# Layer 0 of a graph network: the denominators' matmul with one column of ones as weights in place of 128

### What does this kernel compute?

```python
h = node_states @ kernel
e_feat = jnp.concatenate([h[src], h[dst]], axis=-1)
logits = leaky_relu((e_feat @ kernel_attention)[:, 0], 0.2)
scores = jnp.exp(jnp.clip(logits, -2.0, 2.0))
denom = segment_sum(scores, src)
out = segment_sum(h[dst] * (scores / denom[src])[:, None], src)
# x = layernorm(x + out); layer 1: messages along the edges, summed by node
```

### What does the change do?

The weights of the denominators' matmul become one column of the ones, and its result one row of PSUM. VectorE still adds 128 rows, so the banks' denominators are cleared once before the first set, and TensorE's first sums wait for that.

```diff
@@ VectorE, ahead of the first set
             dve.wait_ge(u_stored, 16 * NODE_STEPS)
+            for q in range(2):
+                last = nc.vector.memset(ps_agg[:, q, 1, 0:WIN0], 0.0)
+            last.then_inc(signs_ready, 1)
+            dve.wait_ge(signs_ready, 4)
             dve.wait_ge(pool_set, 3)
@@ TensorE, sums(n)
                 q, j = n % 2, n % SLOTS
+                if n == 0:
+                    pe.wait_ge(signs_ready, 4)
                 pe.wait_ge(share_ready, n + 1)
...
                 for t in range(UNIT):
-                    last = nc.tensor.matmul(ps_agg[:, q, 1, 0:WIN0], ones[:], share[q][:, t, :], start=t == 0, stop=t == UNIT - 1)
+                    last = nc.tensor.matmul(ps_agg[0:1, q, 1, 0:WIN0], ones[:, 0:1], share[q][:, t, :], start=t == 0, stop=t == UNIT - 1)
                 last.then_inc(summed, 1)
```

### Where does the old version spend its time?

How to read it: one execution, slowest core, us unless ns; L and a number is a source line. 1 busy time by engine, 2 the same in 40 slices (tenths; PEclk the granted TensorE clock), 3 DMA queues, 4 the chain that set the end, 5 groups by cost and what they waited for, 6 DMA issues and landing times. The chain is left out here.

```text
span 8883.9 us, 118001 instructions
## 1 busy us (share of the span) xinstructions
PE 6433.8 (72%) x32272; PEld 5425.0 (61%) x32272; DVE 3670.6 (41%) x10458; ACT 2013.1 (23%) x5246; POOL 6398.1 (72%) x6503
## 2 busy tenths in 40 slices
PE   3567676676666667777776778877778777788776
PEld 1466666666666666666765556655656565566564
DVE  8554444544355444333333333333333333333334
ACT  1222222222222223333331111111111111111112
POOL 1677777777777777766765777777777777777774
PEclk7555555555555555555557888888888888888887
DMA  3232233323223223233332222222222222222223
GB/s 90 46 58 59 59 59 57 59 59 58 59 57 59 58 59 61 65 71 74 73 69 72 79 79 79 78 79 79 79 78 79 78 80 78 79 78 79 78 80 94
DMA packets 463591, 624.36 MB, mean 70 GB/s; under 512 B 229122, under 2 KB 305544, under 8 KB 462742
## 3 DMA queue, kind: packets, MB, share of 16 engines
q0 software_dynamic: 206848, 429.00, 21.1%
q1 hardware_dynamic: 218074, 172.14, 8.0%
q10 hardware_dynamic: 38332, 19.47, 0.8%
HBM read 594.22 MB, written 25.90 MB: 70 GB/s over the span
## 5 line engine op out<-in xcount | busy, mean ns | idle before, releaser
L396 POOL DMA_INDIRECT at_rows_all<-hv,dst_i x3232 | 3284.3, 1016 | 1352.6 <-issue 897.6
L1272 POOL DMA_INDIRECT co_h_src<-h,co_src_i x3232 | 3059.0, 946 | 1044.5 <-issue 950.7
L719 PE MATMUL at_ps_agg<-at_shares_uw,at_rows_all 128*128 128x80 f32 x6464 | 1570.6, 423 | 1307.2 <-DVE at_shares_uw L514 1306.7
L719 PEld LDWEIGHTS at_ps_agg<-at_shares_uw,at_rows_all 128*128 128x128 f32 x6464 | 1411.3, 322 | 1463.7 <-DVE at_shares_uw L514 1448.9
L1328 DVE TENSOR_TENSOR co_msg<-co_ps_f,co_h_src 128x512 f32<-128x512 f32 x808 | 558.7, 691 | 2652.6 <-issue 1511.7
L822 ACT ACTIVATE at_work<-at_shares_uw,at_rows_all 128x80 f32<-128x80 f32 x3232 | 902.6, 350 | 3151.1 <-DMA at_rows_all<-hv,dst_i 2898.0
L1377 PE MATMUL co_ps_agg<-co_share,co_msg 128*128 128x64 f32 x6464 | 972.2, 299 | 859.9 <-DVE co_msg L1328 859.3
L721 PE MATMUL at_ps_agg<-at_shares_uw,at_ones 128*128 128x80 f32 x6464 | 1499.5, 411 | 0.0
L1377 PEld LDWEIGHTS co_ps_agg<-co_share,co_msg 128*128 128x128 f32 x6464 | 884.2, 212 | 968.0 <-DVE co_msg L1328 564.2
L1362 PEld LDWEIGHTS co_ps_f<-co_w_sb,co_hid 128*128 128x128 f32 x6464 | 1190.3, 230 | 423.4 <-issue 361.5
L721 PEld LDWEIGHTS at_ps_agg<-at_shares_uw,at_ones 128*128 128x128 f32 x6464 | 1429.0, 323 | 0.0
(11 more groups left out here) (149 smaller groups left out, 2416.2 us busy)
## 6 DMA issues: line engine op xcount, KB each, us to landing
co_at<-in_attr SPq DMA_DIRECT2D x404, 256.0 KB
at_rows_all<-hv,dst_i POOLq DMA_INDIRECT x3232
co_h_src<-h,co_src_i POOLq DMA_INDIRECT x3232
at_shares_uw<-u_d SPq DMA_DIRECT2D x808, 40.0 KB, 2.9
hv<-at_work ACTq DMA_DIRECT2D x14, 458.5 KB, 5.6
at_rows_all<-in_xT SPq DMA_DIRECT2D x14, 448.0 KB, 4.6
at_keys<-in_x SPq DMA_DIRECT2D x14, 448.0 KB, 3.8
x<-at_sign_row ACTq DMA_DIRECT2D x14, 448.0 KB, 3.1
```

The source lines that it names most:

```text
L396: pool.indirect_dma_start(rows[j][:, t, :], None, hv[:, :], bass.IndirectOffsetOnAxis(e["dst_i"][:, n * UNIT + t:n * UNIT + t + 1], 0)).th ...
L719: nc.tensor.matmul(ps_agg[:, q, 0, 0:WIN0], rows[j][:, t, 0:D], share[q][:, t, :], start=t == 0, stop=t == UNIT - 1)
L1272: pool.indirect_dma_start(h_src[q][:, t, :], None, h1[:, :], bass.IndirectOffsetOnAxis(src_i[q][:, t:t + 1], 0)).then_inc(gathered[2 * q + ...
```

### How fast was the old version?

| | |
|---|---|
| median of 3 runs | 8886.43 us (8884.58 to 8888.67) |
| profiled execution | 8885.63 us, span 8883.9 us |
| mean granted TensorE clock | 0.684 of full speed |
| busy over the span | PE 72%, PE weight loads 61%, DVE 41%, ACT 23%, GpSimd 72% |
| L719 matmuls, loads (6464 passes) | 1570.6 us, 1411.3 us |
| L721 matmuls, loads (6464 passes) | 1499.5 us, 1429.0 us |
| granted clock, 350 to 500 us | 0.50 |
| granted clock, 4800 to 6000 us | 0.86 |

### What was expected?

GpSimd's gathers pace layer 0; updates add waits on sums later. Three blocks at 0.9 us over twelve updates give 32 us; the tail adds a microsecond, the clears take about one; taken as 30 us: 8856 us, range 8836 to 8880.

### What happened to the run time?

The edit hardly moved the run time (-0.35%).

The changed kernel takes 8857.74 us (median of 6 runs, 8849.69 to 8864.70) beside 8888.22 us for the kernel before on the same chip (median of 6, 8884.58 to 8894.36). The ratio is 0.9965 with a 95% interval of 0.9952 to 0.9978: about 30 us, or 0.35%, faster. The profiled execution took 8854.22 us, its span 8852.5 us.

A forecast was written before the change was run, and what follows sets the result against it.

The forecast's parts named there:

- GpSimd's gathers pace layer 0, and TensorE hands its slots back long before they are wanted: Layer 0: gathers of 1.016 us, about 5.3 us a set of four; 70 waits on sums, 22.5 us, are ordinary gaps.
- Three blocks of sums an update lie on the chain of waits: Last chunk, from about 3630 us: sums ahead of h1's product, those freeing the first wait, those behind the transposes; 2.7 us an update.
- 0.9 us is saved a block: Block of ones around updates: 1.71 us falls to about 0.65 us, saving 0.9 us; twelve updates give 32 us.
- Chunks 0 to 2 bring nothing: First three chunks: TensorE returns slots long before they are wanted, so a shorter block of ones should bring nothing.
- VectorE's adds may stretch gathers and cost 73 us: Moved adds lengthen a gather by 0.27 us in every third of 808 sets: 73 us, near 8930 us; slower had 0.07.

### Why was the prediction right, and where it was not?

The forecast was 8856 us, 30 us faster, and the kernel took 8857.74 us, 30.5 us faster. The main cause is the one that was forecast: TensorE's blocks of ones stand in the chain of waits around the thirteen node updates of the last chunk, and they became shorter there. With one column of ones in only 38 of the 808 sets, three places an update, the kernel was 18.1 us faster than before (ratio 0.9981, 0.9972 to 0.9990); with one column in all 202 sets of the last chunk 19.3 us (0.9970 to 0.9989).

- **GpSimd's gathers pace layer 0, and TensorE hands its slots back long before they are wanted: right in the main.** TensorE lost 387 us of busy time and the span 31 us.
- **Three blocks of sums an update lie on the chain of waits: right.** These are the sums ahead of the product for h1 (whose store lets the next load of x go, with the loads of u queued behind it), the sums ahead of the update's transposes, and the sums behind them. The 38 blocks gave as much as all 202. With the ones left out of these 38 sets altogether (and the denominators short of them) the kernel was 54.1 us faster.
- **0.9 us is saved a block: this step failed; the term was sized at about twice what it is.** A set's sums fell from 3.49 to 3.08 us from start to start, 0.41 us. The step took 1 ns a column from a row of two passes over 448 columns, 0.91 us, and gave eight passes over 80 columns 0.65 us. That row stands where the granted clock was 1.00; the blocks around the updates run at 0.50. At 0.50 the same two passes took 1.65 us, and the step's own working would have given 1.18 us (an estimate, 640 of 896 columns); measured were 1.16 us, so the block shrank by 0.54 us. A block that met the upper level took 0.71 us. So scaling by columns held, and the clock level of the row was the error. A smaller part is that the eight passes ahead of the block became 0.13 us longer. By measured sizes three blocks in twelve updates are 3 x 0.41 x 12 = 15 us and not 32; the twelve updates took 961 to 967 us with one column in those places, 977 to 984 us with 128 columns in them.
- **Chunks 0 to 2 bring nothing: not quite.** With one column there alone the kernel was 6.6 us faster, with an interval from 16 us to nothing. From 2500 to 3500 us GpSimd's waits on the sums hardly moved (22.5 to 24.3 us). Over all of chunks 0 to 2 its idle time between gathers was 743 to 746 us in three executions with one column there and 747 to 750 us in five with 128, about 4 us less. The forecast had looked at one stretch and put the rest at nothing.
- **VectorE's adds may stretch gathers and cost 73 us: it did not happen.** The gathers took 3284.3 us in all before, and 3270.8 and 3278.1 us in two executions of the changed kernel. Whether they became a little shorter through the change is open: in chunks 0 to 2 they were 9 us shorter than with 128 columns in two comparisons and no shorter in a third, and with 128 columns they ranged from 2484.3 to 2506.7 us.

So the total came out right by luck, because two errors met: the updates gave 18 to 19 us in place of 32, and the rest, which the forecast had at nothing, gave about 11 us. Of these 6.6 us were measured by the change in chunks 0 to 2 alone; the other 5 us are within the intervals of the comparisons (20 to 43 us for the whole change). What the rest is made of beyond the 4 us of idle time is not shown.

The Trainium skill, "TensorE: Matmul & The Clock Gate", section "LDWEIGHTS (loading the stationary operand)", says that a weight load's time goes with the number of columns alone. The trace agrees with the direction only: the mean load record of the ones fell from 323 to 113 ns for a 128th of the columns. The same page of the Trainium skill, section "Back-to-back issue gap", gives columns over 1.2 GHz for the isolated gap of one matmul at the lower clock, and says that in a stream of weight loads and matmuls both set the spacing. The formula of the Trainium skill gives 67 ns for 80 columns, an estimate; the fp32 passes with one column of weights started 133 ns apart (median at 0.50), twice that, and the measurement decides.

### What carries over to other kernels?

Price a shorter block by the waits that end on it, not by the busy time it sheds: here 387 us of TensorE became 31 us of time, and 38 of 808 blocks carried 18 us of it. Before pricing a pass by another row, read the granted clock of both places: the same two passes took 0.91 us at one level and 1.65 us at the other, in one trace. When two traces differ in a stretch that the change should not touch, profile a neutral kernel on the same chip before explaining it: the kernel before itself differed by 22 us between two chips.

### What did the runs show of the hardware?

Passes of one line of code follow one another at these distances, start to start (medians over a whole trace: the changed kernel's for the second row, that of the kernel before for the others):

| columns of weights | moving columns | granted clock 0.50 | granted clock 1.00 |
|---|---|---|---|
| 1 | 448 | 746 ns (three pairs, 699 to 747) | 375 ns |
| 1 | 80 | 133 ns | 69 ns |
| 128 | 80 | 213 ns | 112 ns |
| 128 | 130 | 217 ns | 112 ns |

With one column of weights the distance goes with the moving columns, about 1.67 ns a column at 0.50 and half of that at 1.00. With 128 columns of weights, 80 and 130 moving columns cost the same. So the narrower weights shorten a pass over 80 columns by three eighths, at either level, and not by the greater part.

The gathers' pace in layer 0 differs between executions and chips: in 2,800 us of the sort 2102, 2103 and 2097 gathers in three executions on one chip with 128 columns of ones there, 2089 in one on another. Their mean while VectorE sorts was 1.03 us (2157.41 us for 2092, before); between 4000 and 4400 us of the kernel before, with no sort running, it was 0.96 us (271.51 us for 283):

```profile
4000.00:4400.00 400.00, 271.51 (x283) 0.54 0.33 73
```

The Trainium skill, "SBUF — State Buffer", section "🔬 SBUF: two separate sides", says that some VectorE instructions and GpSimd's exclude one another at a shared pair of ports. A longer gather beside a busier VectorE agrees with that; no run here isolated it.
